# A transposed copy of x is loaded from memory in place of TensorE's transposes of x

### What does this kernel compute?

```python
def attn(x, Wq, Wk, Wv, Wo, Wg, decay_logits, out_scale):
    q = x @ Wq
    gate = softmax(x @ Wg)
    for i in range(3):
        k = x @ Wk[i]
        v = x @ Wv[i]
        w = sigmoid(decay_logits[i]) ** expn * causal
        scores = einsum('btd,bsd->bts', q, k) * w[None]
        blended += gate[..., i:i + 1] * einsum('bts,bsd->btd', scores, v)
    return blended @ Wo * out_scale

def ffn(x, w_gate, w_up, w_down):
    h = silu(x @ w_gate) * (x @ w_up)
    return keep_2_of_4(h) @ w_down

x = layernorm(x + attn(x, ...))
x = layernorm(x + ffn(x, ...))
```

### Which lines change?

The host lays out a second copy of x, transposed, as a further input. The kernel loads it into two new tiles in SBUF, xT_in, two chunks ahead of its use, and makes xT_h and xT_l from them. TensorE's transposes of x and their waits go; the product for q and k waits itself until the banks ps_a are free. On ScalarE the copy to xT_h moves, inside a turn, from between the squares of the first normalisation to the place behind the copy of v. On VectorE xT_low keeps its place. At the start the transposed chunk is loaded first, and the load of x itself goes behind those of the attention's weights. The size of the scratch memory for dynamic DMA descriptors is also set, to 1024.

```diff
--- before.py
+++ after.py
@@ -62,9 +62,10 @@
         step(Chunk(i * 2 + (first + 1), (first + 1) % 2, i + (first + 1) // 2))
 
 
-def seq_postln_kernel(nc, x, wq, wk, wv, wo, wg, decay_logits, out_scale, w_gate, w_up, w_down, exponents, out):
+def seq_postln_kernel(nc, x, x_t, wq, wk, wv, wo, wg, decay_logits, out_scale, w_gate, w_up, w_down, exponents, out):
     x_v = x.rearrange("(c b) (n p) v -> c p (b n) v", b=CB, p=P)
     out_v = out.rearrange("(c b) (n p) v -> c p (b n) v", b=CB, p=P)
+    xt_v = x_t.rearrange("(c b) (k p) t -> c p k b t", b=CB, p=P)
     POW = NG * P
 
     with ExitStack() as ctx:
@@ -118,6 +119,7 @@
 
 
         xin = [sb(f"xin{k}", [P, NT, V], F32) for k in range(2)]
+        xT_in = [sb(f"xT_in{k}", [P, KT, TOK], F32) for k in range(2)]
         xT_h = sb("xT_h", [P, KT, TOK], F32R)
         xT_l = sb("xT_l", [P, KT, TOK], F32R)
         qk0 = sb("qk0", [P, 2, TOK], F32R)
@@ -168,7 +170,8 @@
         wd_hi, wd_lo = sem("wd_hi"), sem("wd_lo")
 
         x_loaded = [sem(f"x_loaded{k}") for k in range(2)]
-        xT_done, xT_hi, xT_lo = sem("xT_done"), sem("xT_hi"), sem("xT_lo")
+        xT_loaded = [sem(f"xT_loaded{k}") for k in range(2)]
+        xT_hi, xT_lo = sem("xT_hi"), sem("xT_lo")
         qk_done, qk_hi, qk_lo = sem("qk_done"), sem("qk_hi"), sem("qk_lo")
         stacked_q0, stacked_12 = sem("stacked_q0"), sem("stacked_12")
         v_done, v_ready = sem("v_done"), sem("v_ready")
@@ -199,6 +202,11 @@
             def load_x(n):
                 sp.dma_start(xin[n.par][:], x_v[n.c]).then_inc(x_loaded[n.par], 16)
 
+            def load_xT(n):
+                for k in range(KT):
+                    sp.dma_start(xT_in[n.par][:, k].rearrange("p (b t) -> p b t", b=CB),
+                                 xt_v[n.c][:, k]).then_inc(xT_loaded[n.par], 16)
+
             def copy(dst, src, done):
                 sp.dma_start(dst.bitcast(F32), src.bitcast(F32)).then_inc(done, 16)
 
@@ -218,7 +226,7 @@
                 sp.wait_ge(y_ready, c.c * NT + NT)
                 sp.dma_start(out_v[c.c], x1[c.par][:]).then_inc(y_stored[c.par], 16)
 
-            load_x(number(0))
+            load_xT(number(0))
             sp.dma_start(wqk_raw[:, 0], wq.rearrange("(k p) d -> p k d", p=P)).then_inc(wqk_in, 16)
             sp.dma_start(wqk_raw[:, 1:4].rearrange("p i k d -> p (i k) d"),
                          wk.rearrange("i (k p) d -> p (i k) d", p=P)).then_inc(wqk_in, 16)
@@ -230,7 +238,8 @@
             sp.dma_start(scale_col[:], out_scale.unsqueeze(0).to_broadcast([P, 1])).then_inc(wo_in, 16)
             for k in range(2):
                 sp.dma_start(wo_raw[k * D:(k + 1) * D], wo).then_inc(wo_in, 16)
-
+            load_x(number(0))
+            load_xT(number(1))
 
             sp.wait_ge(const_set, 1)
             sp.dma_start(powers_dram[:, 0:P], zeros[:]).then_inc(powers_out, 16)
@@ -244,15 +253,18 @@
             sp.dma_start(wgu_raw[:, 0], w_gate.rearrange("(k p) i -> p k i", p=P)).then_inc(wgu_in, 16)
             sp.dma_start(wgu_raw[:, 1], w_up.rearrange("(k p) i -> p k i", p=P)).then_inc(wgu_in, 16)
             sp.dma_start(wd_raw, w_down.rearrange("(g p j) v -> p g j v", g=NG, j=GRP)).then_inc(wd_in, 16)
+            load_xT(number(2))
             stack(number(1))
 
             def turn(c):
                 n = following(c)
+                load_xT(following(following(n)))
                 store_y(preceding(c))
                 stack(following(n))
                 sp.wait_ge(x1_ready, n.c * NT + NT)
                 load_x(following(following(n)))
 
+            load_xT(number(3))
             sp.wait_ge(x1_ready, NT)
             load_x(number(2))
             stack(number(2))
@@ -416,9 +428,9 @@
             act.activation(decay[:], logit_row[:], ACT.Sigmoid).then_inc(decay_ready, 1)
 
             def xT_high(n):
+                act.wait_ge(xT_loaded[n.par], (n.half + 1) * 16 * KT)
                 for k in range(KT):
-                    act.wait_ge(xT_done, n.c * KT + k + 1)
-                    high(xT_h[:, k], ps_a[k][:], xT_hi)
+                    high(xT_h[:, k], xT_in[n.par][:, k], xT_hi)
 
             def qk_high(n, k):
                 act.wait_ge(qk_done, n.c * 2 + k + 1)
@@ -492,6 +504,8 @@
                     hs_high(p, 1, 1)
                 magnitude(c, 0, 0, not first)
                 v_copy(n)
+                if turn_more:
+                    xT_high(following(n))
                 silu(c, 0, 1)
                 magnitude(c, 0, 1, not first)
                 silu(c, 0, 2)
@@ -511,10 +525,7 @@
                 hs_high(c, 0, 1)
                 silu(c, 1, 3)
                 magnitude(c, 1, 2)
-                squares1(n, range(NT // 2))
-                if turn_more:
-                    xT_high(following(n))
-                squares1(n, range(NT // 2, NT))
+                squares1(n)
                 magnitude(c, 1, 3)
                 if turn_more:
                     qk_high(following(n), 0)
@@ -601,7 +612,7 @@
             def xT_low(n):
                 for k in range(KT):
                     dve.wait_ge(xT_hi, n.c * KT + k + 1)
-                    low(xT_l[:, k], ps_a[k][:], xT_h[:, k], xT_lo)
+                    low(xT_l[:, k], xT_in[n.par][:, k], xT_h[:, k], xT_lo)
 
             def qk_low(n, k):
                 dst = (qk0, k12)[k]
@@ -849,18 +860,11 @@
                     mm = pe.transpose(ps_a[k][:, t * P:(t + 1) * P], src[:, t, k * P:(k + 1) * P], ident[:])
                 mm.then_inc(done, 1)
 
-            def xT(n, banks_used=True):
-                pe.wait_ge(x_loaded[n.par], n.half * 16 + 16)
-                if banks_used:
-                    pe.wait_ge(res1, n.c * NT)
-                elif n.c:
-                    pe.wait_ge(qk_lo, n.c * 2)
-                for k in range(KT):
-                    turn_tiles(xin[n.par], k, xT_done)
-
-            def qk(n):
+            def qk(n, banks_used=True):
                 pe.wait_ge(xT_lo, n.c * KT + KT)
                 for m in range(2):
+                    if banks_used:
+                        pe.wait_ge(res1, n.c * NT - NT + 2 * (m + 1))
                     cols = slice(m * P, (m + 1) * P)
                     for k in range(KT):
                         mm = split_product(ps_a[m][:], (wqk_h[:, k, cols], wqk_l[:, k, cols]),
@@ -1004,8 +1008,6 @@
                 gate_up(c, 1, 2)
                 project(n)
                 gate_up(c, 1, 3)
-                if turn_more:
-                    xT(following(n))
                 down(c, 0, 0, not first)
                 down(c, 0, 1, not first)
                 if turn_more:
@@ -1029,15 +1031,13 @@
 
             first_chunk = number(0)
             pe.wait_ge(ident_step, 2)
-            xT(first_chunk, False)
             pe.wait_ge(wlo, 1)
-            qk(first_chunk)
+            qk(first_chunk, False)
             pe.wait_ge(wlo, 3)
             v(first_chunk, ps_y)
-            xT(number(1), False)
             scores(first_chunk, 0, ps_g[0], 2)
             scores(first_chunk, 1, ps_g[1], 2)
-            pe.wait_ge(xT_lo, 2 * KT)
+            pe.wait_ge(qk_lo, 2)
             for u in range(HEADS):
                 retrieve(first_chunk, u, ps_a[1 - u // NK], False)
                 if u + 2 < HEADS:
@@ -1045,7 +1045,7 @@
             turn_blend(first_chunk)
             pe.wait_ge(wlo, 4)
             project(first_chunk, ps_y)
-            qk(number(1))
+            qk(number(1), False)
             for k in range(KT):
                 x1T(first_chunk, k)
             pe.wait_ge(wlo, 4 + 4 * NG)
@@ -1057,7 +1057,7 @@
             turn(number(CHUNKS - 1), turn_more=False, last=True)
 
 
-_INS = ['L0_attn_x', 'L0_attn_Wq', 'L0_attn_Wk', 'L0_attn_Wv', 'L0_attn_Wo', 'L0_attn_Wg', 'L0_attn_decay_logits',
+_INS = ['L0_attn_x', 'x_turned', 'L0_attn_Wq', 'L0_attn_Wk', 'L0_attn_Wv', 'L0_attn_Wo', 'L0_attn_Wg', 'L0_attn_decay_logits',
         'L0_attn_out_scale', 'L0_ffn_w_gate', 'L0_ffn_w_up', 'L0_ffn_w_down']
 
 
@@ -1066,8 +1066,9 @@
     import concourse.bacc as bacc
     from concourse.bass_utils import run_bass_kernel_spmd
 
-    nc = bacc.Bacc("TRN2", target_bir_lowering=False, num_devices=1)
-    arrays = {name: np.ascontiguousarray(inputs[name]) for name in _INS}
+    nc = bacc.Bacc("TRN2", target_bir_lowering=False, num_devices=1, dynamic_dma_scratch_size=1024)
+    given = dict(inputs, x_turned=np.asarray(inputs['L0_attn_x']).transpose(0, 2, 1))
+    arrays = {name: np.ascontiguousarray(given[name]) for name in _INS}
     arrays['L0_attn_out_scale'] = arrays['L0_attn_out_scale'].reshape(1)
 
     arrays['exponents'] = np.arange(NG * P).reshape(P, NG).astype(np.float32)
```

### What does the profiler show before the change?

How to read it: one execution, slowest core, us unless ns; L and a number is a source line. 1 busy time by engine, 2 the same in 40 slices (tenths; PEclk the granted TensorE clock), 3 DMA queues, 4 the chain that set the end, 5 groups by cost and what they waited for, 6 DMA issues and landing times.

```text
span 460.3 us, 7038 instructions
## 1 busy us (share of the span) xinstructions
PE 416.8 (91%) x2528; PEld 371.1 (81%) x2528; DVE 326.6 (71%) x537; ACT 201.8 (44%) x406; POOL 149.5 (32%) x209
## 2 busy tenths in 40 slices
PE   3692598999999999999999999999999999899952
PEld 3592487788898989888988989888989898788951
DVE  2348415678779795979587967877797968688961
ACT  3454522173507551664237351745076415653233
POOL 1305204012327223540526032623172134621504
PEclk9955779699999999999999999999999999999977
DMA  4950320006000420025001600151004200100002
GB/s 98 242 227 0 79 80 2 0 2 149 12 1 9 120 78 2 1 67 140 0 0 46 160 0 0 46 119 42 1 0 110 51 2 2 46 1 0 1 0 91
DMA packets 17934, 23.34 MB, mean 51 GB/s; under 512 B 4339, under 2 KB 13046, under 8 KB 17910
## 3 DMA queue, kind: packets, MB, share of 16 engines
q1 hardware_dynamic: 17910, 23.02, 18.4%
HBM read 8.33 MB, written 4.20 MB: 27 GB/s over the span
## 4 chain that ended last, share of the span: by engine, by line
PE 78%; DVE 9%; POOL 4%; ACT 2%; issue 2%; DMA 2%; SPq 2%; POOLq 0%; DVEq 0%; ACTq 0%
PE ps_g L843 6%; PE ps_u L843 6%; PE ps_g L845 6%; PE ps_g L844 6%; PE ps_u L844 6%; PE ps_u L845 6%; PE ps_y L971 5%; PE ps_y L973 5%; PE ps_y L972 5%; PE ps_a L891 4%; PE ps_a L843 3%; PE ps_a L849 3%; PE ps_a L844 3%; PE ps_a L845 3%; PE ps_a L909 3%; PE ps_a L908 3%
## 5 line engine op out<-in xcount | busy, mean ns | idle before, releaser
L448 ACT ACTIVATE sil_all<-ps_g 128x512 f32<-128x512 f32 x64 | 38.0, 593 | 122.7 <-PE ps_g L845 122.7
L656 DVE TENSOR_TENSOR h_all<-sil_all,ps_u 128x512 f32<-128x512 f32 x64 | 43.7, 683 | 35.4 <-PE ps_u L845 30.9
L971 PE MATMUL ps_y<-wd_h,hs_h 128*128 128x256 f32 x224 | 64.9, 290 | 0.0
L973 PE MATMUL ps_y<-wd_h,hs_l 128*128 128x256 f32 x224 | 62.6, 279 | 0.0
L972 PE MATMUL ps_y<-wd_l,hs_h 128*128 128x256 f32 x224 | 62.5, 279 | 0.0
L843 PE MATMUL ps_g<-x1T_h,wgu_h 128*128 128x512 f32 x128 | 53.4, 417 | 1.1 <-DVE x1T_l L599 1.1
L454 ACT ACTIVATE habs<-h_all 128x512 f32<-128x512 f32 x64 | 40.1, 626 | 31.8 <-DVE h_all L656 29.5
L843 PE MATMUL ps_u<-x1T_h,wgu_h 128*128 128x512 f32 x128 | 51.8, 405 | 0.0
L845 PE MATMUL ps_g<-x1T_h,wgu_l 128*128 128x512 f32 x128 | 51.5, 402 | 0.0
L844 PE MATMUL ps_g<-x1T_l,wgu_h 128*128 128x512 f32 x128 | 51.4, 402 | 0.0
L844 PE MATMUL ps_u<-x1T_l,wgu_h 128*128 128x512 f32 x128 | 51.2, 400 | 0.0
(11 more groups left out here) (134 smaller groups left out, 1055.2 us busy)
## 6 DMA issues: line engine op xcount, KB each, us to landing
xin<-in_L_attn_x SPq DMA_DIRECT2D x8, 512.0 KB, 3.5
qdup<-qk SPq DMA_DIRECT2D x16, 256.0 KB, 3.9
kst<-k SPq DMA_DIRECT2D x32, 128.0 KB, 2.7
out_y<-x SPq DMA_DIRECT2D x7, 512.0 KB, 3.0
kst<-qk SPq DMA_DIRECT2D x16, 128.0 KB, 3.9
h_all<-in_L_ffn_w_gate SPq DMA_DIRECT2D x1, 1024.0 KB, 6.2
h_all<-in_L_ffn_w_up SPq DMA_DIRECT2D x1, 1024.0 KB, 8.2
habs<-in_L_ffn_w_down SPq DMA_DIRECT2D x1, 1024.0 KB, 10.1
```

What stands on the lines that cost most here:

```text
L448: act.activation(sil[m % 2], ps_g[m % 2][:], ACT.Silu).then_inc(sil_ready, 1)
L656: dve.tensor_tensor(h[g][:, m], sil[m % 2], ps_u[m % 2][:], ALU.mult).then_inc(h_ready, 1)
L971: pe.matmul(dst, hs_h[g][:, m, cols], wd_h[:, g, j], start=opens, stop=False, skip_group_check=True)
L973: mm = pe.matmul(dst, hs_l[g][:, m, cols], wd_h[:, g, j], start=False, stop=closes, skip_group_check=True)
```

### How fast was the old version?

| | |
|---|---|
| time, median of 3 runs (lowest to highest) | 460.73 us (459.89 to 461.24) |
| span of the profiled execution | 460.3 us |
| busy: TensorE (PE) matmuls, its weight loads (PEld) | 416.8 us (91%), 371.1 us (81%) |
| busy: VectorE (DVE), ScalarE (ACT), GpSimd (POOL) | 326.6 us (71%), 201.8 us (44%), 149.5 us (32%) |
| chain of work that ended last | PE 78%, DVE 9%, POOL 4%, ACT 2% |
| read from HBM, written | 8.33 MB, 4.20 MB |

### What was expected?

TensorE, never waiting from the second turn on, was taken to bound the kernel. Transposes save 5.2 us, the late silu gives back 4.5, the start costs 0.7: about zero, so 460.8 us, range 457.0 to 465.5.

### Faster or slower?

Slower: a run takes 0.64% more time than it did.

| | before | after |
|---|---|---|
| time, median of 6 runs each (lowest to highest) | 461.03 us (459.89 to 462.16) | 464.09 us (462.33 to 464.42) |
| ratio to before, 95% interval | | 1.0064 (1.0043 to 1.0085) |
| span of the profiled execution | 460.3 us | 462.6 us |

A forecast was written before the change was run, and what follows sets the result against it.

The forecast's parts named there:

- The start, sized at 0.7 us: Loads before TensorE's first product: x's load split in two delays the weights and crowds small transfers; 0.7 us lost.
- The delayed weights: At the start: one more load issue of about 0.45 us ahead of the weights delays them; part of 0.7 us.
- the crowd: At the start: the three loads behind the weights crowd the small transfers; part of 0.7 us, not sized alone.
- The transposes, priced at 0.87 us a turn: TensorE, six turns preparing a later chunk: removing eight transposes of x saves some 0.87 us each, 5.2 us in all.
- The gain given back by the late silu: Mid-turn: xT_h copy delays the second silu 1.06 us against 0.16 slack; TensorE waits 0.9 us in five turns, 4.5 us.
- The feared way: Five turns after the first: waits lower the granted clock, each costing 1 to 2 us more; about 468 us; slower overall 0.32.
- The sum: Whole kernel: 5.2 us gained, 4.5 given back, 0.7 charged at the start; about zero change, 460.8 us.

### Why the prediction came out as it did

**The main cause of the slower time** is the order of the loads at the start. The changed kernel issues 1 MB (x of the first chunk and the transposed second chunk) just ahead of a 3 KB write of decay powers, whose landing the issuing queue waits for before it goes on. The write went out 0.91 us later than before, the wait for it grew from 3.05 to 5.20 us, and everything behind it in the queue came later: the read of the decay mask, the next load of x, and the copies that lay out q and k for the scores, for which TensorE waits. The first scores started at 25.13 us instead of 21.29. With the loads of x moved behind the feed-forward weights and that of the transposed second chunk behind the mask's read, and nothing else changed, the scores started at 21.02 us and the kernel took 460.66 us instead of 464.09.

**The start, sized at 0.7 us: this step failed.** The prediction named two costs, the loads that crowd the small transfers and the weights delayed by one more issue of about 0.45 us, and charged 0.7 us for both together. Measured, the start is 3.84 us late at the first scores and 4.38 us at the first product of the feed-forward layer. The delayed weights cost next to nothing: the first product of all started at 9.00 us, before at 8.88. So the term that was mis-sized is the crowd, and it had no working of its own. From 8 to 11 us the DMA engines moved 299 to 355 GB/s in the changed kernel; at that rate 1 MB alone is 3.0 to 3.5 us, an estimate. And while the queue waits for a landing behind that 1 MB, nothing listed behind the wait goes out: the mask's read was issued at 13.98 us instead of 10.92, and the copy of q at 14.92 us, although q was ready at 13.26.

The Trainium skill, "DMA: Bandwidth & Descriptors", section "Queues, rings and completion order", says that each DMA engine consumes the descriptors of one ring in ring order. The trace agrees: behind the 1 MB the small write released its waiter 5.20 us after its issue, without the 1 MB ahead of it 3.05 us (before) and 3.11 us (loads issued later).

**The transposes, priced at 0.87 us a turn: right.** With ScalarE's copy moved into its idle time, so that nothing else is lost, a turn takes 48.28 us against 49.13 before, 0.85 us less. The price is read from when the next instruction starts, not from the durations: the eight transposes have a median of 272 ns each, 2.2 us in sum, but they overlap.

The Trainium skill, "TensorE: Matmul & The Clock Gate", section "Part 4: PE-mode transpose", gives about 275 ns for a 128x128 transpose in one kernel's context, beside a figure for bf16 in isolation. The trace agrees with that as a duration, 272 ns in fp32; in the stream of this kernel one cost 0.85 / 8 = 0.11 us.

**The gain given back by the late silu, priced at 0.9 us in five turns and nothing in the first: right.** The prediction had the copy to xT_h push ScalarE's next silu, VectorE's mask behind that and so TensorE. In the changed kernel ScalarE copies xT_h (1.15 us) ahead of the second silu, and TensorE then waits 0.53 to 0.62 us in the matmul rows, once in each of the turns two to six; in the first turn such waits stay at four, as before. By the starts of the instructions around the wait a turn loses 0.81 us there: from the first of the six products ahead of the wait to the next scores it takes 2.84 us (2.14 and 0.70) instead of 2.03 (1.45 and 0.58). The turns came out equal, 49.12 against 49.13 us. So a change that removed work from the busiest engine left its turn as long as it was, by the place of one copy in another engine's list. Moved back to where the copy stood in the kernel before, it makes TensorE wait elsewhere, ahead of the product for q and k (0.31 us) and, in its weight loads, ahead of x1's transposes (0.30 us): that place was free only as long as the transposes took their time, and the kernel took 463.47 us.

**The feared way, the granted clock falling in the five waits: did not happen.** Over the five turns with such waits the granted clock was 1.00, as before.

**The sum.** By the profiled executions: 4.38 us lost up to the first product of the feed-forward layer, 1.97 us gained in the first turn, 0.05 us in the next five, together 2.4 us of loss; the spans differ by 2.3, the medians of all runs by 3.06. The forecast of 460.8 us was 3.3 us too low. In its terms the start is 3.7 us longer than the 0.7 charged, and the first turn gives back 1.1 us more than the 0.87 counted for it. That surplus was not tested: the granted clock in the turn was 0.86 instead of 0.84, and two kernels with the same code in it differ by 1.4 us there (48.21 and 49.57). That the time still fell into the range, which went up to 465.5 us, is in part luck: the way to a slower end that the prediction named was the clock, and the time came out slower by another.

With the loads of x behind the feed-forward weights and the copy in ScalarE's idle time, both at once, the kernel took 457.65 us, 0.9917 of before (0.9888 to 0.9947): the change was worth making without its two losses, and what the two edits gain adds up within the noise. Not tried were the size of the scratch memory for descriptors by itself (it is the same in every kernel measured after the change, so the 3.4 us that the order of the loads won back are not its work), and which of the two early loads weighs more.

### What carries over to other kernels?

Where an instruction is moved in an engine's list, find what stands behind it at the new place and how much slack the chain from there to the busiest engine has: here 1.15 us of copy met 0.16 us of slack, while an idle time of 1.12 us stood open later in the same turn. Before loads are moved to the front, look for the points where the issuing queue waits for a landing; big loads that are needed late go behind those points. Price the removal of pipelined matmuls by the start of the next instruction, not by their durations.

### What did the runs show of the hardware that was not expected?

A 3 KB write whose waiter went on 3.05 us after the issue held it for 5.20 us with 1 MB issued in the 2.1 us before it. The busy times of four-us stretches at the start (DMA share next to last, GB/s last) show what the DMA engines did meanwhile. The kernel before:

```profile
8.00:12.00 4.00, 3.12 (x7) 2.48 (x8) 1.37 (x4) 0.57 (x3) 0.00 (x0) 1.00 0.09 2
12.00:16.00 4.00, 4.00 (x21) 3.48 (x20) 1.38 (x2) 1.14 (x3) 0.00 (x0) 1.00 0.99 243
```

The changed kernel:

```profile
8.00:12.00 4.00, 3.00 (x7) 2.47 (x8) 1.45 (x4) 0.59 (x4) 0.00 (x0) 1.00 0.83 261
12.00:16.00 4.00, 4.00 (x26) 3.54 (x25) 1.38 (x2) 1.63 (x3) 0.00 (x0) 1.00 0.24 42
```

In both kernels there is a stretch in which the DMA engines stand nearly empty, because the queue waits for the small write and has not issued what follows. Before, it is 8 to 12 us (share 0.09); in the changed kernel the 1 MB is moved first, and the empty stretch comes behind it (share 0.24 from 12 to 16 us). So the scores are not late by more idle time of the DMA engines: up to the first scores their mean share is 0.68 of 21.29 us before and 0.72 of 25.13 us after, which leaves 6.8 and 7.0 us idle, while the busy time rises from 14.5 to 18.1 us, 3.6 of the 3.84 us. With the loads issued later it is 0.66 of 21.02 us, 7.1 us idle and 13.9 busy. This fits a 1 MB that costs its full transfer time where it stands ahead of the wait. Whether it would be moved in the empty stretch, if it were issued between the small write and the wait, was not tried.
